# Distance attention: the first softmax in key-major form, two batches of four heads to a unit

### What is the reference?

```python
scores = einsum('bhqd,bhkd->bhqk', q, k) / sqrt(dk)
sc = softmax(where(dam, scores, NEG)) * src_mask * dam
distcum = cumsum(sc, axis=-1)
disttot = sum(sc, axis=-1, keepdims=True)
pos = abs(arange(S)[None, :] - arange(S)[:, None])
dist = sqrt(clip((disttot - distcum) * pos, 0.0, None))   # suffix sums over the keys
te = clip(exp(dist * -softplus(gammas)), 1e-05, 100000.0)
scores = where(dam, where(src_mask, scores * te, NEG), NEG)
out = einsum('bhqk,bhkd->bhqd', softmax(scores), v)
```

### What was edited?

A unit of a layer is now two of the head pairs (four heads: `c` of the width) of both batches. The 128 partitions hold 64 queries of batch 0 and 64 of batch 1; the keys are cut in halves, so that there are late and early queries against first and last keys, and the tile of early queries with last keys is left out of all that follows the first softmax (768 instead of 1024 elements). The row maximum is subtracted ahead of the turn (`d1`), the differences are turned on TensorE (`t1`), and the exponential reads the turned blocks straight from PSUM (`e1`), 512 at a time. The keys now lie on the partitions: the suffix sums are matmuls of the masked exponentials with triangles of ones (`sel` on GpSimd, `c`), the row sums matmuls of two columns (`z1`). GpSimd makes position times factor (`pf`), VectorE multiplies (`x`). The second softmax is done alike: `s2`, `max2`, subtraction on GpSimd (`d2`), turn (`t2`), exponential from PSUM into SBUF (`e2`), with no copies of turned blocks. Its row sums are matmuls with ones inside `att`, and 1/z is exp(-ln z) on ScalarE (`zln`, `zexp`). The cross attention subtracts its maximum ahead of the turn too, and has 16 more such matmuls a unit. The values lie in halves of 64 keys. All blocks of `diag` are made on GpSimd. The warm-up matmuls inside the order are gone, and all five orders and the allotment of banks are new.

```diff
-        E, X (4 slots), probs_f, rz_wide                       # tiles
+        xd = sb("xd", [P, XD_SLOTS, UW])      # 3 slots
+        ep = sb("ep", [P, EP_SLOTS, UW])      # 3 slots
+        em = sb("em", [P, EM_SLOTS, 2, 2 * P])
+        pf = sb("pf", [P, PF_SLOTS, 2 * XW])  # XW = 3 * P
...
 # TensorE
-            def probs_turn(ps, g, u, half):
-                for j in range(4):
-                    mm = nc.tensor.transpose(ps[:, j * S:(j + 1) * S], X[:, X_SLOT[g, u], i * S:(i + 1) * S], ident[:, :])
+            def first_turn(ps, g, u, r):
+                    if r == 0:
+                        hide(g, u)                       # four bf16 matmuls, 64 x 64, 256 columns
+                    for i, tile in enumerate(TURNED):    # four
+                        mm = nc.tensor.transpose(ps[:, i * P:(i + 1) * P], x[:, tile * P:(tile + 1) * P], ident[:, :])
+            def totals(g, u):
+                for r in range(2):
+                    for n, (i, e) in enumerate(tiles):   # four
+                        mm = nc.tensor.matmul(out[:, first:first + 2],
+                                              ep[:, EP_SLOT[g, u], r * BANK + i * P:r * BANK + (i + 1) * P],
+                                              total_col[:, group // 2, :], start=(n == 0), stop=(n == 3))
+            def suffix_sums(ps, g, u, r):
+                masked, whole = em[:, EM_SLOT[g, u], r, :], ep[:, EP_SLOT[g, u], r * BANK:(r + 1) * BANK]
+                nc.tensor.matmul(tiles[:, 0:2], masked[:, 0:P], behind[:, :, :].rearrange("p h (i k) -> p i h k", i=2),
+                                 start=True, stop=False)
+                nc.tensor.matmul(tiles[:, 0], whole[:, 2 * P:3 * P], behind[:, :, HALF:S], start=False, stop=False)
+                return nc.tensor.matmul(tiles[:, 2], masked[:, P:2 * P], behind[:, :, HALF:S], start=False, stop=True)
+            def second_turn(ps, g, u, r):
+                for i, tile in enumerate(TURNED[:3]):
+                    mm = nc.tensor.transpose(ps[:, i * P:(i + 1) * P], x[:, tile * P:(tile + 1) * P], ident[:, :])
             def attend(ps, g, u):
-                    nc.tensor.transpose(ps[...], rz_wide[:, W_SLOT[g, u], c * P:(c + 1) * P], ident[:, :])   # two
-                        for j in range(4):
-                            mm = nc.tensor.matmul(ps[j * DK:(j + 1) * DK, c * S:(c + 1) * S], v_t[...],
-                                                  probs[:, i * S:(i + 1) * S], start=True, stop=True)
+                    for b in range(G):
+                        for r, j, keys, dims in places:   # four
+                            nc.tensor.matmul(ps[dims, ...], v, tiles[:, :, b * HALF:(b + 1) * HALF], ...)     # 128 columns
+                        for r, j, keys, dims in places:
+                            nc.tensor.matmul(ps[dims, ...], v, probs[keys, ...], ...)                          # 64
+                    for r, j, keys, dims in places:
+                        nc.tensor.matmul(ps[dims, T:2 * T]..., ones_v[keys, :], tiles, ...)                    # 256
+                    for r, j, keys, dims in places:
+                        mm = nc.tensor.matmul(late_q, ones_v[keys, :], probs[keys, ...], ...)                  # 128
+            def values(ps, w, src, row):                 # 16 matmuls of 128 x 64 weights, 128 columns, for 4 of 256
...
 # ScalarE
-            def exps(...):
-                for h in range(UH):
-                    a = nc.scalar.activation(dst[:, places], src[:, places], ACT.Exp, bias=minus_max[:, h:h + 1],
-                                             accum_out=sums[:, h:h + 1])
+            def exp1(g, u, part):
+                return nc.scalar.activation(ep[:, EP_SLOT[g, u], part * BANK:(part + 1) * BANK], ps[:, :], ACT.Exp)
+            def exp2(g, u, part):
+                return nc.scalar.activation(ep[:, EP_SLOT[g, u], part * BANK:part * BANK + 3 * P], ps[:, 0:3 * P], ACT.Exp)
+            def total_log(g, u):
+                return nc.scalar.activation(rzw[:, RZ_SLOT[g, u], 0:n], ps[:, n:2 * n], ACT.Ln)
+            def inverse(g, u):
+                return nc.scalar.activation(z, z, ACT.Exp, scale=-1.0)
...
 # VectorE
-            def later_keys(g, u):
-                nc.vector.tensor_tensor_scan(e, chain[FIRST_KEY_MASK[l]][:, ::-1], e, 0.0, ALU.mult, ALU.add)
-            def distance(g, u):
-                for i in range(UH):
-                    ins = nc.vector.scalar_tensor_tensor(out=X[...], in0=E[...], scalar=rz1[...], in1=pos_f[...], ...)
+            def difference(g, u):
+                for h in range(2):
+                    ins = nc.vector.tensor_tensor(by_keys(dst)[:, h], by_keys(ps)[:, h],
+                                                  shift1.to_broadcast([P, 4, 2, HALF]), ALU.add)
+            def distance(g, u, part):
+                return nc.vector.tensor_tensor(xd[:, XD_SLOT[g, u], tiles], ps[:, 0:XW], pf[:, PF_SLOT[g, u], tiles], ALU.mult)
...
 # GpSimd (less_max2 is the same shape as positions)
-                nc.gpsimd.affine_select(out=x, in_=x, compare_op=ALU.is_gt, fill=MASKED, ...)     # 1024
+        def positions(eng, ops, name, g, u):
+            for i, (e, _) in enumerate(TILES[:3]):        # 256 elements each
+                ins = ops.tensor_tensor(dst[:, i], pos[...].to_broadcast(shape), factor[...].to_broadcast(shape), ALU.mult)
+        def select(eng, ops, name, g, u):
+            finish(ops.tensor_tensor(dst, src, mask, ALU.mult), name, ("sel", u))                 # 512 elements
```

More of the change, by code:

```diff
@@ L47 @@
 T = G * S
+BANK = 512
+HALF = P // 2
 UH = 8
 UW = UH * S
-BANK = 512
-HALF = P // 2
-FIRST_KEY_MASK = [1, 1, 0]
+XW = 3 * P
+LATE, EARLY = 0, 1
+TILES = ((LATE, 0), (LATE, 1), (EARLY, 0), (EARLY, 1))
+TURNED = (1, 2, 0, 3)
+STRICT = (False, False, True)
 SMALL_W = ("k0", "k1", "v0", "v1", "xk", "xv", "o0", "o1", "k2", "v2", "o2", "xq", "xo")
@@ L78 @@
 ROOT_FLOOR = 1e-19
+TINY = 1e-30
 ROOT_SCALE = DK ** -0.25
@@ L90 @@
[L90 to L94, removed]
@@ new lines @@
+3.load.ctx_f 0.store 3.load.pad_mask 1.store 2.store 3.store
+"""
+BANKS = ("0120103201202130312132102302013230321132130102302302103223013210232132320120321202030133120321102020"
+         "1031201230231032012101312013130231032322312313210210123032130103122132121031021303010302302320132031"
+         "0212312323102103230103231230212301321302333120203130032130120231230321232012102120313031232323021232"
+         "01013221021310331303012010100")
+SCORES_SLOTS = ("0101010101010101010010101010101101011010")
@@ L286 @@
-keys_order = {True: Order(KEYS, "diag", chosen=of_layer), False: Order(KEYS, "diag", chosen=of_cross)}
-DIAG_SLOTS = 2
-DIAG_SLOT = {(g, step[1]): slot for order in keys_order.values() for (g, step), slot in order.slots(DIAG_SLOTS).items()}
-max1_order, dist_order, x_order, max2_order, recip_order, sums_order, tok_order = (
-    Order(VECTOR, kind) for kind in ("max1", "dist", "x", "max2", "recip", "sums", "tok"))
-exp1_order = Order(SCALAR, "exp1", chosen=of_layer)
-xexp_order = Order(SCALAR, "exp1", chosen=of_cross)
@@ new lines, with chosen_slots @@
+MAKER = {event: name for name in ("pe", "act", "dve", "pool") for event in TABLES[name]}
+def chosen_slots(table, kind, text, chosen=lambda g, step: True):
+    order = Order(table, kind, chosen=chosen)
+    slot = {event: int(s) for event, s in zip(order.events, text, strict=True)}
+    before, held = {}, {}
+    for event in order.events:
+        before[event] = held.get(slot[event])
+        held[slot[event]] = event
+    return {(g, step[1]): s for (g, step), s in slot.items()}, {(g, step[1]): last for (g, step), last in before.items()}
@@ new lines, in first_part @@
+def first_part(g, step):
+    return step[2] == 0
+scores_order = Order(TENSOR, "scores")
+S_SLOT, S_BEFORE = chosen_slots(TENSOR, "scores", SCORES_SLOTS)
+XD_SLOTS, EP_SLOTS, EM_SLOTS, PF_SLOTS, RZ_SLOTS = 3, 3, 2, 2, 2
+XD_SLOT, XD_BEFORE = chosen_slots(VECTOR, "d1", DIFFERENCE_SLOTS)
+EP_SLOT, EP_BEFORE = chosen_slots(SCALAR, "e1", EXPONENTIAL_SLOTS, first_part)
+sel_order, pf_order, zln_order = Order(POOL, "sel"), Order(POOL, "pf"), Order(SCALAR, "zln")
+EM_SLOT = {(g, step[1]): slot for (g, step), slot in sel_order.slots(EM_SLOTS).items()}
@@ L297 @@
+PF_SLOT = {(g, step[1]): slot for (g, step), slot in pf_order.slots(PF_SLOTS).items()}
+RZ_SLOT = {(g, step[1]): slot for (g, step), slot in zln_order.slots(RZ_SLOTS).items()}
+UNITS = 8
+UNIT = {(g, step[1]): slot for (g, step), slot in scores_order.slots(UNITS).items()}
 GEN_BANKS = 4
@@ L512, in build @@
+        res_done, stats_done, moments_done, var_done, scaled_done = (
+            sem(n) for n in ("res_done", "stats_done", "moments_done", "var_done", "scaled_done"))
         out_done = sem("out_done")
@@ L583, in unit_heads, with once @@
-        def unit_heads(ap):
-            return ap.rearrange("p (h k) -> p h k", k=S)
+        opened = set()
+        def once(name):
+            first = name not in opened
+            opened.add(name)
```

(195 more changed lines are left out.)

926 lines of the change are left out of this document (402 added, 524 removed).

### Where does the old version spend its time?

The page is one execution under the profiler, slowest core; times in us unless marked ns, Lnnn a source line. Parts: engine busy times, 40 slices in busy tenths (PEclk is TensorE's granted clock), DMA queues, the critical chain, the costliest instruction groups (busy, mean ns, idle before and its releaser), DMA issues.

```text
span 446.1 us, 8598 instructions; the slowest of 8 cores (430.7 to 446.1 us)
## 1 busy us (share of the span) xinstructions
PE 389.6 (87%) x2822; PEld 282.5 (63%) x2822; DVE 373.9 (84%) x832; ACT 331.3 (74%) x1266; POOL 172.8 (39%) x237
## 2 busy tenths in 40 slices
PE   7878778988978889998989879978989999899993
PEld 3555555676756668845758657765768756786562
DVE  4799999997999888998999989999689773318773
ACT  1479798988979769699898988586757965542770
POOL 5046235237762650323638512532440444005321
PEclk9989699996999999999999989999998888888887
DMA  6699720002201000000000100000000000000000
GB/s 149 72 281 289 259 73 1 2 0 38 82 1 26 0 25 0 1 3 0 2 1 24 50 0 1 1 1 2 1 0 2 0 2 0 1 1 24 3 25 24
DMA packets 8840, 16.41 MB, mean 37 GB/s; under 512 B 4226, under 2 KB 4798, under 8 KB 8028
## 3 DMA queue, kind: packets, MB, share of 16 engines
q1 hardware_dynamic: 7820, 15.19, 12.4%
q10 hardware_dynamic: 976, 0.67, 0.9%
HBM read 14.78 MB, written 1.07 MB: 36 GB/s over the span
## 4 chain that ended last, share of the span: by engine, by line
DVE 46%; PE 32%; issue 9%; ACT 8%; POOL 3%; DMA 1%; ACTq 0%; DVEq 0%; POOLq 0%
DVE X L1170 9%; PE gen_ps L796 7%; PE gen_ps L947 5%; DVE E L1158 5%; PE gen_ps L859 4%; DVE X L1180 4%; PE gen_ps L804 4%; DVE nm L1149 4%; DVE nm L1185 3%; DVE res L1216 3%; PE gen_ps L897 3%; DVE stats L1223 3%; ACT E L1027 3%; DVE res L1229 2%; DVE tok L1243 2%
## 5 line engine op out<-in xcount | busy, mean ns | idle before, releaser
L1027 ACT ACTIVATE X<-X,nm 128x128 f32<-128x128 f32 x192 | 74.3, 399 | 6.1 <-DVE nm L1185 6.0
L1027 ACT ACTIVATE E<-scores_ps,nm 128x128 f32<-128x128 f32 x192 | 67.3, 389 | 9.9 <-DVE nm L1149 9.9
L947 PE MATMUL gen_ps<-down_w,hidden 128*128 128x256 f32 x256 | 61.4, 396 | 1.2 <-DVE hidden L636 1.2
L796 PE MATMUL gen_ps<-f_buf,up_w 128*128 128x256 f32 x256 | 60.8, 392 | 1.6 <-DVE probs_f L599 1.6
L1170 DVE SCALAR_TENSOR_TENSOR X<-E,rz,pos_f 128x128 f32<-128x128 f32 x192 | 55.6, 358 | 0.4
L859 PE MATMUL gen_ps<-ident,X 128*128 128x128 f32 x320 | 49.4, 293 | 7.3 <-ACT X L1027 4.1
L947 PEld LDWEIGHTS gen_ps<-down_w,hidden 128*128 128x128 f32 x256 | 49.6, 198 | 9.4 <-DVE hidden L636 1.5
L796 PEld LDWEIGHTS gen_ps<-f_buf,up_w 128*128 128x128 f32 x256 | 49.0, 197 | 9.7 <-DVE probs_f L599 2.0
L1158 DVE TENSOR_TENSOR_SCAN E<-chain,E 128x1024 f32<-128x1024 bf16 x24 | 53.9, 2246 | 0.0
L859 PEld LDWEIGHTS gen_ps<-ident,X 128*128 128x128 f32 x320 | 38.1, 148 | 22.8 <-issue 14.1
L1308 POOL TENSOR_SCALAR_AFFINE_SELECT X<-X 128x1024 f32<-128x1024 f32 x24 | 26.3, 1096 | 67.6 <-DVE X L1180 56.3
(11 more groups left out here) (132 smaller groups left out, 815.7 us busy)
## 6 DMA issues: line engine op xcount, KB each, us to landing
up_w<-in_up SPq DMA_DIRECT2D x2, 1024.0 KB, 10.5
down_w<-in_down SPq DMA_DIRECT2D x2, 1024.0 KB, 13.4
small_w<-in_small_w SPq DMA_DIRECT2D x3, 512.0 KB, 9.5
norms<-in_norms SPq DMA_DIRECT2D x1, 1536.0 KB, 13.4
small_w<-in_small_w SPq DMA_DIRECT2D x1, 1280.0 KB, 5.7
ctx_f<-in_ctx_f SPq DMA_DIRECT2D x4, 256.0 KB, 6.7
x_f<-in_x_f SPq DMA_DIRECT2D x4, 256.0 KB, 4.7
ctx_t<-in_ctx_t SPq DMA_DIRECT2D x4, 256.0 KB, 6.1
```

Of the source, the lines that this page charges most:

```text
L796: mm = nc.tensor.matmul(ps[:, i * T:(i + 1) * T], w[:, k, c * P:(c + 1) * P], src[:, k, :], start=(k == 0), stop=(k == C - 1))
L947: nc.tensor.matmul(out, hidden[:, f, b * S:(b + 1) * S], down_w[l][:, f, :], start=(f == 0), stop=False)
L1027: a = nc.scalar.activation(dst[:, places], src[:, places], ACT.Exp, bias=minus_max[:, h:h + 1], accum_out=sums[:, h:h + 1])
```

### How long did it take before?

| | before |
|---|---|
| median of 3 runs | 453.04 us (450.53 to 454.28) |
| span of the profiled execution, slowest core | 446.1 us, 8598 instructions |
| spans of the 8 cores | 430.7 to 446.1 us |
| TensorE matmul busy | 389.6 us (87%), 2822 records |
| VectorE busy | 373.9 us (84%), 832 |
| ScalarE busy | 331.3 us (74%), 1266 |
| GpSimd busy | 172.8 us (39%), 237 |
| chain that ended last | VectorE 46%, TensorE 32%, issue 9%, ScalarE 8% |
| mean granted TensorE clock, that core | 0.926 |

### What was predicted before the run?

TensorE was expected to bind throughout: 390 us busy plus 116 of net new matmuls makes 506, less perhaps 25 of hidden pipeline ends, plus 15 to 20 for start, end and waits, giving 498 us, 8 times in 10 between 452 and 540.

### Did it help?

New time over old: 1.211, so slower.

The kernel after the change takes 1.211 times as long as the one before (95% interval 1.205 to 1.216): three of its six runs took 544 to 546 us, where the six of the one before took 450.5 to 455.0; in its other three, some cores had a mean clock of 0.82 to 0.87 and the time was 570 to 597 us. At 0.92 the spans are 540 to 544 us after and, in the profiled execution before, 442 to 446; at 0.971 to 0.976 they are 517 to 519 after and 431 to 434 before.

What follows compares the result with a forecast made beforehand.

Steps and rivals of the forecast that it cites:

- 25 are pipeline ends that a fuller engine hides: TensorE's summed busy time of 506 us: perhaps 25 us of it were pipeline ends that would vanish once the engine is fuller.
- idle time: Start, end and waits for the longer chain through a busier GpSimd: 15 to 20 us added to TensorE's time.
- the row sums: Eight two-column matmuls a layer unit on TensorE, sixteen records estimated at 0.07 us each: 1.2 us a unit.
- suffix sums: New TensorE matmuls in each layer unit, four records at 0.24 us and eight near 0.12: 1.9 us a unit.
- the second turn: Six added transposes on TensorE in each layer unit: 0.9 us a unit, 22 us in all.
- the layers' attention: The ones in the attention matmuls less two transposes, on TensorE: 0.7 us a layer unit, 17 us in all.
- the mask: Added TensorE work for the mask: 0.1 us a layer unit, 2.4 us in all.
- The cross attention and the values: Added TensorE work outside the layer units' 115 us: 12 us more.
- VectorE's relief: Scan, products, copies and shorter tiles leave VectorE, subtractions and new products come back: some 90 of 374 us go.
- The rival of the prediction: Two-column and 128-column records cost only 0.045 us, TensorE gains 50 us, kernel takes about 438 us; faster by over 1%: 0.18.

### Why the prediction missed

The direction and the cause were forecast: TensorE, already busy for 390 of 446 us, takes on about 116 us of net new matmuls and becomes the bound throughout, so that taking some 90 us off VectorE does not help. The forecast time was 498 us with a range of 452 to 540; the kernel took 544 to 546 us, 1.211 times the time before.

**The main cause of the outcome.** TensorE's busy time grew from 390 to 516 us, and only 27 us of the span of 543 are left without it. That TensorE is the bound was shown from both sides: with the two-column row-sum matmuls issued twice, TensorE's busy time and the span of a core at a clock of 0.92 both grew by 51 us; with the operands of both sums of the first softmax in bf16 the span fell by 57 to 67 us at like clock. With a GpSimd step of 43 us moved to the half-idle VectorE the time stayed, 544 to 546 us against 540 to 544. And the old kernel with 960 transposes added took 0.77 us more for each us of TensorE's time, as the change does with 0.74: 101 us more work, 78 more span, against 120 and 88.

**The step that failed: "25 are pipeline ends that a fuller engine hides".** The prediction summed TensorE's busy time to 506 us, took 25 off because matmuls that follow each other closely hide the ends of one another, and added 15 to 20 for idle time. The measured busy time is 516, not 481. The 390 us that the sum started from were already a time in which overlapping matmuls count once (the busy times of its groups, taken alone, add up to 435). What could still be hidden was small: the matmuls that both kernels have took about 6 us less in all, while the row sums and suffix sums cost more than their prices. The gap of 45 us between 498 and the span of 543 is made up of these 25, of 10 by which the sum was short (516 against 506), and of 10 more idle time (27 against 15 to 20). The run's time is another 2 us above the span of its slowest core.

**The term that was mis-sized: the row sums.** They were put at 0.07 us a record, 28.8 us in all, as matmuls of two columns; no row stood behind that estimate. Each record took 0.119 us between starts (0.126 of busy time), 45.8 us in all, nearly as much as a record of 128 columns with such weights (0.12 to 0.14). Every f32 matmul has two records, each with a load of 128 x 128 weights, 204 ns in the mean, and these loads overlap and keep the load side busy for 48.1 us, practically the whole time of the row sums. That they set the pace is read from this and from the narrow weights: behind weights of 32 columns a record of 128 columns took 0.029 to 0.045 us. In bf16 the load took 96 ns and the record 0.043. The Trainium skill, TensorE: Matmul & The Clock Gate, section on the weight-path perf modes, says that fast weight load comes by itself for 128 weights of a type other than FP32 and measures about a factor of two; the trace agrees in size, with 204 against 96 ns, though it does not show which mode was on.

**The other terms.** The suffix sums were put at 45.6 us and took 51.7; the second turn at 22 and took 20.0; the layers' attention at 17 more and took 14.4; the mask at 2.4 and took 5.8. The cross attention and the values were put at 12 more and came out at about nothing: 5.5 for the ones, less 3.1 for the product with the values and 2.3 for making them. VectorE's relief was put at 90 us and was 77.

**The clock.** It does not explain the miss, as the profiled cores had 0.926 before and 0.918 after, but it moves single terms. On a core at 0.976 (in the kernel with the GpSimd step moved) the suffix sums took 46.8 us, close to what was forecast, and the row sums 44.6, as dear as ever. A kernel that TensorE bounds pays more for a lower clock: within one execution, cores of the kernel after at 0.973 and 0.918 took 516.8 and 542.3 us, 25 apart, and cores of the kernel before at 0.976 and 0.899, further apart in clock, took 431.2 and 444.6, 13 apart.

**Idle time.** Of the 27 us, 9 stand before the first scores, which wait for the mask's rows by DMA, and another 9 in the last 43 us of the span.

**The rival of the prediction** was that two-column and 128-column records cost no more than the narrow ones (0.045 us), so that TensorE gains 50 us and the kernel takes 438. It fell with 0.119 us for the first and 0.12 to 0.14 for the second. Its own sum does not come out either: with the row-sum and short suffix-sum records at 0.045 us the gain of 116 us falls by 24, and by another 16 with the six transposes, to 76 and not to 50.

### What carries over to other kernels?

Before work is moved from one engine to another, write down how full the receiver is in the stretches where the giver binds: here TensorE was at 82 to 94% from 100 to 300 us of the kernel before, and idle for 56 us in all, which leaves no room for 126 us, whatever the giver gains. Price a matmul by its weight load as well as by its columns, and an f32 one twice: a reduction by two columns behind 128 x 128 f32 weights cost 0.119 us a record, nearly what a product with 128 columns did. Such sums were cheap here in two other forms, in bf16 (0.034 us a record between starts) and with the ones as narrow weights of 32 columns and the data moving (0.034 to 0.045 us for 128 columns); whether the second form would serve these row sums was not tried. Take nothing off a sum of busy times for overlap without a row that shows it. When the new bound is TensorE, give the time at each of the clocks that the rows show.

### What did the runs show of the hardware?

The granted clock had a third level beside 1.2 and 2.4 GHz in the records: 0.81, mostly for 100 to 160 us, in one piece or broken by short falls to 0.5. In the profiled run after the change all eight cores had it for 120 to 127 us between about 12 and 173 us of the span, and their mean clocks were 0.918 to 0.923. The Trainium skill, TensorE: Matmul & The Clock Gate, Part 1, knows this level, as a peak-current limit of 13/16 that takes a whole die when three of its cores run dense matmuls and is held while the load lasts. The level agrees; its reach and its end do not, and the measurement decides. In the kernel with the second subtraction moved to VectorE cores 2 and 3 had it for 120 to 127 us early in the run, cores 4 and 5 for 149 us from 328 us on, cores 0 and 1 for about 23 near the end, and cores 6 and 7 never; in the kernel with bf16 sums cores 4 and 5 alone had it, for 146 to 149 us. So cores went down in pairs. In the run after the change it ended at 173 us, though TensorE stayed 97 to 100% busy in each stretch of 50 us from 200 to 500. Such a stretch early in the run costs about 25 us of the kernel after (516.8 against 542.3 us on cores of one execution).

The old kernel with 960 more transposes never showed that level in its profiled run, with clocks of 0.979 to 0.995 and TensorE 93% busy, while the kernel with the row sums twice spent 95 to 124 us at 0.5 on its cores, next to 36 to 44 of the kernel after the change. TensorE's busy share alone (93% and 96%) thus does not order the clocks of these kernels. What does was not tried, and stays open.

One step of GpSimd took less time than the rows of the kernel before gave for it: the same 128 x 256 multiplication by a column took 1147 ns written with one operation, and 479 ns written with a second one (times 1.0) behind it; at 128 x 128 it was 664 against 384 ns. The layout of the operands changed with it for the larger one, and VectorE was less busy beside it, so what of it is the form alone was not tried.
